# One PSUM ring of eight for a two-layer decoder, the causal mask added by VectorE within the row maximum, and three Newton steps

### What does this kernel compute?

```python
x = x + _L0_attn_ref(_layernorm(x), ...)    # softmax(q k^T / 4 + ALiBi, causal) v, projected
x = x + _L0_xattn_ref(_layernorm(x), ctx)   # 16 heads of 64
x = x + _L0_ffn_ref(_layernorm(x), ...)     # ternary weights, activations rounded to 127 levels
x = x + _L1_attn_ref(_layernorm(x), ...)    # causal power attention: (q k^T)^2 with decay gates
x = x + _L1_xattn_ref(_layernorm(x), ctx)   # 8 heads of 64
x = x + _L1_ffn_ref(_layernorm(x), ...)     # fp4 weights and activations
```

### Which lines change?

The ring grows from six banks to eight, and the attention sums take their banks from it: `sum` in layer 0 from the first `pv` of a half to `out`, `near_sum` and `far_sum` in layer 1 to `out_both`. `far_sum` takes its bank only at the half's first diagonal tile. In the row maxima of layer 0 the matmul that added the causal mask on diagonal tiles is gone; VectorE adds the mask and takes the maximum in one instruction, which also writes the masked scores back to the bank. The inverse root of the layer norms takes three Newton steps in place of four, and the rounding of activations to 127 levels folds a scalar instruction into its neighbour.

```diff
-RING = 6
+RING = 8
...
+def sums_begun(step):
+    kind, at = step[0], step[1:3]
+    if kind == "pv" and step[3] == 0:
+        return [("sum", *at)]
+    if kind == "weigh":
+        return [("near_sum", *at)] * (step[3] == 0) + [("far_sum", *at)] * (step[3] == step[2] * TPB)
+    return []
+
+def sums_ended(step):
+    return {"out": [("sum", *step[1:])], "out_both": [("near_sum", *step[1:]), ("far_sum", *step[1:])]}.get(step[0], [])
...
-            if kind in FILLS_A_BANK and not (kind in ("x_out", "f_down") and step[-1]):
+            fills = kind in FILLS_A_BANK and not (kind in ("x_out", "f_down") and step[-1])
+            for fill in [step] if fills else sums_begun(step):
                 i = idle.pop(0)
-                self.bank[step] = i
-                self.before[step] = held.get(i)
-                held[i] = step
+                self.bank[fill] = i
+                self.before[fill] = held.get(i)
+                held[i] = fill
...
+            for fill in sums_ended(step):
+                idle.append(self.bank[fill])
+                times["scalar"] += 1
+                self.emptied[fill] = "scalar", times["scalar"]
...
             def max_(n, h, t, half):        # TensorE
-                mm = e.matmul(bank[:, 0:width], SQ[s][0:MAX_ROW, h, t * P:(t + 1) * P],
-                              SK[s][0:MAX_ROW, h, k0:k0 + width], start=True, stop=True)
-                if diag:
-                    mm = e.matmul(bank[:, width - P:width], ident_bf[:, :], mask_qk[:, :], start=False, stop=True,
-                                  skip_group_check=True)
-                mm.then_inc(results, 1)
+                e.matmul(bank[:, 0:width], SQ[s][0:MAX_ROW, h, t * P:(t + 1) * P],
+                         SK[s][0:MAX_ROW, h, k0:k0 + width], start=True, stop=True).then_inc(results, 1)
...
             def pv(n, half, kt):            # TensorE
                 if kt == 0:
-                    go.wait_ge(out_emptied[half], out_uses(n, half))
+                    go.wait_ge(*free("sum", n, half))
...
-                for _ in range(4):
+                for _ in range(3):
...
             def max_(n, h, t, half):        # VectorE
-                e.reduce_max(row_max[:, h, t, half:half + 1], bank[:, 0:max_width(t, half)], AX.X).then_inc(vector_emptied, 1)
+                width, to = max_width(t, half), row_max[:, h, t, half:half + 1]
+                if half == t // TPB:
+                    masked = e.tensor_tensor_reduce(bank[:, 0:width], bank[:, 0:width], mask_qk[:, HALF - width:HALF], 1.0,
+                                                    NEG, ALU.add, ALU.max, to)
+                    masked.then_inc(vector_emptied, 1)
+                else:
+                    e.reduce_max(to, bank[:, 0:width], AX.X).then_inc(vector_emptied, 1)
...
-                note(e.tensor_scalar(si[:, 0:1], si[:, 0:1], 1e-5, None, ALU.max))
+                note(e.tensor_scalar(si[:, 0:1], si[:, 0:1], 1e-5, 1.0 / 127.0, ALU.max, ALU.mult))
                 after()
                 note(e.reciprocal(si[:, 1:2], si[:, 0:1]))
-                after()
-                note(e.tensor_scalar(si[:, 1:2], si[:, 1:2], 127.0, None, ALU.mult))
```

More of the change, by code:

```diff
@@ L498, in build @@
         banks = [ctx.enter_context(nc.psum_tensor(f"bank{i}", [P, HALF], F32)) for i in range(8)]
-        out_banks = banks[6:8]
         X = sb("X", [P, BATCH, NT, C])
@@ L502, in build @@
         masks_f = sb("masks_f", [P, 2, P])
-        mask_qk, mask_kq = sb("mask_qk", [P, P], BF16), sb("mask_kq", [P, TPB, P], BF16)
+        mask_qk, mask_kq = sb("mask_qk", [P, HALF], BF16), sb("mask_kq", [P, TPB, P], BF16)
         SQ = [sb(f"SQ{i}", [P, HG, T], BF16) for i in range(2)]
@@ L582, in build @@
         results, vector_emptied, scalar_emptied = sem("tensor_results"), sem("vector_emptied"), sem("scalar_emptied")
-        out_emptied = [sem(f"out_bank_emptied{i}") for i in range(2)]
         dve_own, act_own, pool_own = sem("dve_own"), sem("act_own"), sem("pool_own")
@@ L631, in free @@
             return empty(*before) if before else (results, 0)
-        def out_uses(n, half):
-            return n if n < BATCH * NG else BATCH * NG + (n - BATCH * NG) * 2 + half
         def group(n):
@@ L815, in max_ @@
                 s, width, k0 = n % 2, max_width(t, half), half * HALF
-                diag = half == t // TPB
                 go.wait_ge(SQ_here[s], operands_here(n) - 16)
                 go.wait_ge(SK_here[s], operands_here(n))
-                go.wait_ge(masks_made, 1)
                 go.wait_ge(*free("max", n, h, t, half))
-                mm = e.matmul(bank[:, 0:width], SQ[s][0:MAX_ROW, h, t * P:(t + 1) * P],
-                              SK[s][0:MAX_ROW, h, k0:k0 + width], start=True, stop=True)
-                if diag:
-                    mm = e.matmul(bank[:, width - P:width], ident_bf[:, :], mask_qk[:, :], start=False, stop=True,
-                                  skip_group_check=True)
-                mm.then_inc(results, 1)
+                e.matmul(bank[:, 0:width], SQ[s][0:MAX_ROW, h, t * P:(t + 1) * P],
+                         SK[s][0:MAX_ROW, h, k0:k0 + width], start=True, stop=True).then_inc(results, 1)
             def max_rows_(n):
@@ L849, in pv @@
                 l, b, g, _ = group(n)
-                width = key_span(half, kt)[1]
+                bank, width = bank_of("sum", n, half), key_span(half, kt)[1]
                 go.wait_ge(*empty("values", l, b, NT - 2))
                 if kt == 0:
-                    go.wait_ge(out_emptied[half], out_uses(n, half))
+                    go.wait_ge(*free("sum", n, half))
                 for h in range(HG):
@@ L856, in pv @@
                     pr = prob[places.prob["exp", n, half, kt, h] % NPROB]
-                    mm = e.matmul(out_banks[half][h * STRIP:(h + 1) * STRIP, HALF - width:HALF],
+                    mm = e.matmul(bank[h * STRIP:(h + 1) * STRIP, HALF - width:HALF],
                                   head_strip(V_all, kt, g * HG + h), pr[:, 0:width], start=kt == 0,
@@ L863, in normalise @@
                 bank = bank_of("normalise", n, half)
-                go.wait_ge(out_emptied[half], out_uses(n, half) + 1)
+                go.wait_ge(*empty("sum", n, half))
                 go.wait_ge(*free("normalise", n, half))
@@ L913, in weigh @@
                 l, b, g, _ = group(n)
-                near, far = out_banks
+                near = bank_of("near_sum", n, half)
                 q0, width = key_span(half, kt)
@@ L919, in weigh @@
                     go.wait_ge(*empty("values", l, b, NT - 2))
-                    go.wait_ge(out_emptied[0], out_uses(n, half))
-                    go.wait_ge(out_emptied[1], out_uses(n, half))
+                    go.wait_ge(*free("near_sum", n, half))
                 probs = [prob[places.prob["power", n, half, kt, h] % NPROB] for h in range(HG)]
@@ L931, in weigh @@
                 if diag:
+                    far = bank_of("far_sum", n, half)
+                    if kt == half * TPB:
+                        go.wait_ge(*free("far_sum", n, half))
                     for h in range(HG):
@@ L939, in near_ @@
                 bank = bank_of("near", n, half)
-                go.wait_ge(out_emptied[0], out_uses(n, half) + 1)
+                go.wait_ge(*empty("near_sum", n, half))
                 go.wait_ge(*free("near", n, half))
@@ L947, in far_ @@
                 bank = bank_of("far", n, half)
-                go.wait_ge(out_emptied[1], out_uses(n, half) + 1)
+                go.wait_ge(*empty("far_sum", n, half))
                 go.wait_ge(*free("far", n, half))
@@ L1159, in begin @@
                 e.tensor_copy(ident_bf[:, :], ident[:, :])
-                e.tensor_copy(mask_qk[:, :], masks_f[:, 0, :])
+                e.memset(mask_qk[:, 0:HALF - P], 0.0)
+                e.tensor_copy(mask_qk[:, HALF - P:], masks_f[:, 0, :])
                 e.tensor_copy(mask_kq[:, :, :], masks_f[:, 1:2, :].to_broadcast([P, TPB, P])).then_inc(masks_made, 1)
@@ L1477, in b_norm @@
                 go.wait_ge(tern_made, 3)
-                note(e.tensor_scalar(si[:, 2:3], si[:, 0:1], tern_scale[:, 0:1], 0.5 / 127.0, ALU.mult, ALU.mult))
-                note(e.tensor_scalar(si[:, 3:4], si[:, 0:1], tern_scale[:, 1:2], 1.0 / 127.0, ALU.mult, ALU.mult))
+                note(e.tensor_scalar(si[:, 2:3], si[:, 0:1], tern_scale[:, 0:1], 0.5, ALU.mult, ALU.mult))
+                note(e.tensor_scalar(si[:, 3:4], si[:, 0:1], tern_scale[:, 1:2], None, ALU.mult))
                 after()
@@ L1507, in b_quant @@
                 quantised(b_hid[:, t % 2], b_hid[:, t % 2], b_hq[:, t % 2], si).then_inc(b_hq_made, 1)
-                note(e.tensor_scalar(si[:, 5:6], si[:, 0:1], tern_scale[:, 2:3], 1.0 / 127.0, ALU.mult, ALU.mult))
+                note(e.tensor_scalar(si[:, 5:6], si[:, 0:1], tern_scale[:, 2:3], None, ALU.mult))
             def b_down(b, t):
@@ L1730, in out_ @@
                     go.wait_ge(*full("normalise", (turn - 2) // 2, turn % 2))
```

(6 more changed lines are left out.)

### What did one profiled run look like?

The page is one execution under the profiler, slowest core; times in us unless marked ns, Lnnn a source line. Parts: engine busy times, 40 slices in busy tenths (PEclk is TensorE's granted clock), DMA queues, the critical chain, the costliest instruction groups (busy, mean ns, idle before and its releaser), DMA issues. The chain is left out here.

```text
span 3008.8 us, 43268 instructions
## 1 busy us (share of the span) xinstructions
PE 2408.8 (80%) x16030; PEld 1410.1 (47%) x16030; DVE 1944.5 (65%) x4585; ACT 1443.0 (48%) x3177; POOL 734.8 (24%) x1088
## 2 busy tenths in 40 slices
PE   4897879868789777688778877877988689879767
PEld 2444435434445433344345444544555356546545
DVE  2654576577465787565766568656756676667667
ACT  2455434434433343334545566645755566657411
POOL 0010012100012002120023332333543344446322
PEclk8998889989899897898999989987999889889889
DMA  6244321112402103311121121222121211220000
GB/s 174 61 111 93 91 77 38 29 44 44 134 18 48 45 2 72 89 32 25 45 58 29 39 54 30 46 57 40 31 49 29 66 25 44 57 52 8 26 29 15
DMA packets 95376, 154.74 MB, mean 51 GB/s; under 512 B 12062, under 2 KB 79782, under 8 KB 88542
## 3 DMA queue, kind: packets, MB, share of 16 engines
q1 hardware_dynamic: 87358, 120.85, 17.9%
q0 software_dynamic: 7808, 31.13, 3.4%
HBM read 102.92 MB, written 49.02 MB: 50 GB/s over the span
## 5 line engine op out<-in xcount | busy, mean ns | idle before, releaser
L1724 ACT ACTIVATE prob<-bank 128x512 f32<-128x512 f32 (+3 forms) x768 | 346.5, 495 | 391.5 <-PE bank L841 199.2
L1277 DVE TENSOR_REDUCE row_max<-bank 128x1 f32<-128x512 f32 (+3 forms) x768 | 385.5, 550 | 203.0 <-PE bank L824 177.9
L1763 ACT ACTIVATE prob<-prob 128x512 f32<-128x512 f32 (+3 forms) x768 | 368.0, 523 | 118.0 <-DVE prob L1328 116.3
L821 PE MATMUL bank<-SK,SQ 102*128 102x512 bf16 (+3 forms) x768 | 246.0, 359 | 97.7 <-DMA SK<-const_ones_rows 40.2
L1969 POOL TENSOR_TENSOR prob<-prob,Y 128x128 f32<-128x128 f32 x512 | 239.2, 489 | 272.1 <-ACT prob L1763 270.7
L841 PE MATMUL bank<-SQ,SK 105*128 105x512 bf16 (+3 forms) x768 | 247.9, 355 | 54.3 <-DVE row_max L1277 19.1
L1027 PE MATMUL bank<-arena 128*128 128x385 f32 (+2 forms) x640 | 256.2, 528 | 33.8 <-DMA arena<-VO_dram 21.0
L909 PE MATMUL bank<-SQ,SK 96*128 96x512 bf16 (+3 forms) x768 | 209.6, 349 | 88.0 <-DVE prob L1328 65.8
L1055 PE MATMUL bank<-arena 128*128 128x256 f32 (+1 forms) x960 | 261.5, 401 | 3.1 <-DVE arena L1422 1.4
L1328 DVE TENSOR_SCALAR prob<-bank 128x512 int32<-128x512 int32 (+3 forms) x384 | 202.5, 548 | 67.2 <-PE bank L909 65.7
L1658 ACT ACTIVATE arena<-bank 128x256 f32<-128x256 f32 (+5 forms) x260 | 131.8, 510 | 194.9 <-PE bank L758 65.9
(11 more groups left out here) (207 smaller groups left out, 4519.2 us busy)
## 6 DMA issues: line engine op xcount, KB each, us to landing
qk_dram<-qk_parts SPq DMA_DIRECT2D x128, 192.0 KB, 2.8
SQ<-qk_dram SPq DMA_DIRECT2D x32, 384.0 KB
SK<-qk_dram SPq DMA_DIRECT2D x32, 384.0 KB
SQ<-qk_dram SPq DMA_DIRECT2D x32, 256.0 KB
SK<-qk_dram SPq DMA_DIRECT2D x32, 256.0 KB
A_dram<-arena SPq DMA_DIRECT2D x48, 154.0 KB
VO_dram<-arena SPq DMA_DIRECT2D x48, 154.0 KB
arena<-fp_gu_dram POOLq DMA_DIRECT2D x4, 1408.0 KB, 6.5
```

Source lines behind the costliest of these rows:

```text
L821: mm = e.matmul(bank[:, 0:width], SQ[s][0:MAX_ROW, h, t * P:(t + 1) * P], SK[s][0:MAX_ROW, h, k0:k0 + width], start=True, stop=True)
L1277: e.reduce_max(row_max[:, h, t, half:half + 1], bank[:, 0:max_width(t, half)], AX.X).then_inc(vector_emptied, 1)
L1724: e.activation(prob[number % NPROB][:, 0:width], bank[:, 0:width], ACT.Exp).then_inc(scalar_emptied, 1)
L1763: e.activation(pr, pr, ACT.Square, bias=EPS_POW / 2, scale=0.5).then_inc(squared, 1)
```

### How fast was the old version?

| | |
|---|---|
| median of three runs | 3006.21 us (2999.2 to 3007.65) |
| the profiled execution | 3010.13 us, span 3008.8 us |
| TensorE matmuls (PE) busy | 2408.8 us, 80% |
| VectorE (DVE) busy | 1944.5 us, 65% |
| ScalarE (ACT) busy | 1443.0 us, 48% |
| GpSimd (POOL) busy | 734.8 us, 24% |
| mean granted TensorE clock | 0.898 of full speed |
| mask matmuls of the row maxima, L824 | 512, records of 235 ns on average |
| reductions of the row maxima, L1277 | 768, 385.5 us, 550 ns on average |

### What was predicted before the run?

The kernel was taken as bound mostly by TensorE, 80% busy, with VectorE at 65% most often making it wait; 25 us (mask) plus 30 us (ring) gave 55 us less, 2953 us, range 2910 to 3000.

### What happened to the run time?

Run time went down by 2.6%.

The changed kernel takes 2924.66 us (median of 4 runs, 2922.88 to 2932.81) against 3002.99 us for the kernel before on the same chip: a ratio of 0.9744, 95% interval 0.9718 to 0.9769, 78 us less.

What follows compares the result with a forecast made beforehand.

Steps and rivals of the forecast that it cites:

- the three places: Mask matmuls leaving TensorE, 25 us; VectorE's combined pass against fewer small instructions, nothing; more free banks in the ring, 30 us.
- The ring's term: TensorE's waits for VectorE's banks in powers and score products, 107 us: about one more bank returns a quarter to a third, 30 us.
- The mask's term: Layer 0 row maxima: 512 mask matmuls of about 0.06 us leave TensorE, 31 us, most reaching the end, 25 us taken.
- The price of the combined pass: VectorE, layer 0 row maxima: mask and maximum in one pass cost 0 to 65 ns more per tile, say 20 us over 512.
- The small instructions: VectorE, layer norms and quantisations: some 13 and 12 us removed, set against the combined pass's cost, so nothing counted.
- The slower outcome: Combined add and maximum takes about 0.3 us more: 150 us on VectorE, half passed to TensorE, about 3030 us; slower chance 0.08.

### Why was the prediction right, and which terms were off?

The change took 78 us off (0.9744 of the time before) where 53 us were predicted, and the 2924.7 us lie within the range of 2910 to 3000. The direction and the three places were right; that the sum came near is in part luck, since one term was 13 us too large and two were 29 and 17 us too small. The main cause is the ring. With the ring alone changed, the kernel fell from 3006.6 to 2947.8 us, 59 us. With the whole change but seven banks in the ring in place of eight it took 2976.8 us, no measurably better than the mask and the small instructions make it by themselves: their ratios, 0.9959 and 0.9942, multiply to 0.9901, and it measured 0.9897, within 0.3% either way. So it is the number of banks that other work can use that counts. In layer 0 one attention sum holds a bank, which leaves seven of eight; before the change six were left, and a ring of seven leaves six again.

What more banks do is plain in the opening, where no sum is held yet and the common ring has two more. TensorE in the kernel with only the mask moved, six banks in the ring (timeline, start us, us, and in brackets the idle time before and its releaser):

```profile
79.11 1.75 PE L819 MATMUL bank<-SK,SQ 102*128 102x128 bf16 x8
81.03 0.28 PE L819 MATMUL bank<-SK,SQ 102*128 102x256 bf16 x1 [0.17 <-DVE row_max L1274]
81.57 0.34 PE L819 MATMUL bank<-SK,SQ 102*128 102x384 bf16 x1 [0.26 <-DVE row_max L1278]
82.10 0.39 PE L819 MATMUL bank<-SK,SQ 102*128 102x512 bf16 x1 [0.19 <-DVE row_max L1274]
82.65 0.70 PE L809 MATMUL bank<-attn_w,xnT 128*128 128x256 f32 x2 [0.15 <-DVE row_max L1278]
```

And in the full change, eight banks:

```profile
80.04 2.08 PE L834 MATMUL bank<-SK,SQ 102*128 102x128 bf16 x11
82.27 0.91 PE L824 MATMUL bank<-attn_w,xnT 128*128 128x256 f32 x3 [0.15 <-DVE row_max L1295]
```

With six banks eight score tiles run on and then each further one stops for a reduction; with eight, all eleven run through and the values behind them start after 2.2 us (80.04 to 82.27) instead of 3.5 (79.11 to 82.65). In the kernel before, the mask matmuls stand between these score tiles, and no wait for a reduction does; the values start 3.6 us after the first of the eleven (78.22 to 81.84), at a granted clock of 0.50 in the first 2 us. So the stretch shows what the ring is worth to a TensorE that has lost the mask matmuls; the ring's 59 us were measured with them in place.

**The ring's term was half its size.** The prediction priced it at 30 us, a quarter to a third of 107 us in three rows of TensorE's waits: the powers (65.8 us) and the two score products (22.4 and 19.1 us). It measured 59 us, of which the four-run clock of 0.904 against 0.899 is a part. Two things were off in that step. It took the gain from the wrong rows: in the full change the powers fell from 65.8 to 34.9 us, with 23.4 us turning up at the gate matmul in two waits of 11.7 us, and the score products stayed within 1 us. In a common ring a step waits for whoever used its bank last, and over all rows the waits that name VectorE fell from 342 to 291 us with the ring alone, while those that name GpSimd rose by 31; TensorE's idle time fell by 24 us in all (600 to 576), less than the 30 predicted. And it counted waits alone: 38 of the 62 us between the two profiled executions are less busy time for the same matmuls, for which the prediction had no term. Of these some 22 are the higher clock, by an estimate from the matmuls' added records (5,755 and 5,703 us, clock 0.898 and 0.905), and the rest records that overlap more.

**The mask's term was too large.** The prediction took 25 of 31 us, from a pace of 0.06 us for each of 512 matmuls. With the mask on no engine the kernel took 2914.7 us and with the mask matmuls 2929.0, so they cost 14 us, less than half of what they occupy the array for. The pace was right: when the mask alone was moved, TensorE's busy time fell by 31 us. The step that failed is that most of it would reach the end: TensorE's idle time rose by 15 us in its place (600 to 615), since it then waited more for VectorE (354 us against 342). On the pace, the Trainium skill (TensorE: Matmul & The Clock Gate, section Back-to-back issue gap) gives 128 columns a gap of about 56 ns at the high clock, and the trace's 0.06 us agrees; the 81 ns that the section gives for a sustained stream with weight loads is not what this trace shows. And with the combined pass the kernel is 10 us slower than with no mask (2914.7 against 2924.7 us). On the kernel before, the move alone gave 12 us; beside the wider ring what is left is 4 us, which cannot be told from nothing (0.9750 with the mask on TensorE, 0.9744 on VectorE).

**The price of the combined pass was about right, its form was not.** The prediction let it cost VectorE 20 us more; VectorE's busy time rose by 15 us with the mask alone, and is 16 us higher in the full change than without any mask. The pass is two instructions, and their records (704 and 142 ns at 512 columns) look 160 ns dearer than a reduction (686), but the accumulator read lies over the start of the next instruction: the next one follows after 0.61 us, and after 0.60 behind a plain reduction. The Trainium skill (VectorE: DVE Perf Modes, section Two Vector instructions with no wait between them) says that an operation that also writes out its accumulator is two instructions; the 512 reads of 142 ns in the trace agree.

**The small instructions were set to nothing, and gave 17 us.** The prediction balanced 25 us of removed Newton steps and scalar instructions against 20 us of the combined pass, all on an engine taken to have slack. Alone they took VectorE's busy time down by 23 us and the kernel by 17 us (95% interval 11 to 24): about 0.7 us for each busy microsecond, all of it as less idle time of TensorE, whose waits that name VectorE fell from 342 to 316 us. That these instructions stand in chains for which TensorE waits fits this; no run followed the chains. The pass went with 10 us of loss for 16 us of busy time, though there the clock is 0.897 to 0.902 against 0.903 to 0.906, and 16 of the 21 us between the two profiled executions are TensorE's busy time. So it is shown for the small instructions, and not for the pass, that an engine busy 65% of the time has no slack for them.

In sum, the prediction had 25 for the mask, 30 for the ring and 0 for the rest, 55 us. Measured one at a time it is 12, 59 and 17, 88 us, of which 78 remain together (the ratios multiply to 0.9708, and 0.9744 was measured); the overlap is the mask's: the ratios of ring and small instructions multiply to 0.9748, and with these two and the mask left on TensorE it measured 0.9750. The slower outcome, a combined pass dearer by 0.3 us, did not come.

### What carries over to other kernels?

Count the banks that are free for the rest of the work. The rows of the steps nearest to the change do not price one more: in a common ring a late consumer holds up whoever comes next, waits move to other steps and other engines, and busy time fell too, from matmuls closer together and a higher clock. Here idle time gave 24 us and busy time 38. Two banks set aside for long sums are dear where only one of them is in use at a time. Short serial instructions on an engine at 65% can be worth as much as matmuls on one at 80%, when a chain for which the other engine waits runs through them.

### What did the runs show of the hardware?

An add and maximum in one operation costs VectorE about what a maximum alone costs by pace: 0.61 us from start to start at 512 columns where a maximum alone beside it takes 0.60, though its two records are 704 and 142 ns long. With the pass in place of 512 plain maxima VectorE is busy for 16 us more, 31 ns for each. The granted clock went its own way with the order of work: 0.888 to 0.893 with a ring of seven, 0.903 to 0.905 with the ring of eight alone, 0.897 to 0.902 in the full change, for nearly the same matmuls. A percent of clock is up to 24 us of TensorE's 2,400 busy us here, by estimate, as much as the smaller parts of the change. No run held the clock fixed, so the share of the clock in the ring's gain is an estimate, and whether the ring itself raised the clock was not tested beyond its being higher in all four runs.
